# Stacked queries transposed one unit sooner, and a new order of the first maxima, in a two-layer attention and FFN kernel

### Which function is being tuned?

```python
x = x + _L0_xattn_ref(_layernorm(x), ctx_1024, ...)
x = x + _L0_ffn_ref(_layernorm(x), ...)
x = x + _L1_xattn_ref(_layernorm(x), ctx_1024, fside_BxSx2_0, fside_BxSx2_0, ...)   # here
x = x + _L1_ffn_ref(_layernorm(x), ...)

# _L1_xattn_ref
q = (x @ Wq).reshape(b, n, 32, 16)
k, v = jnp.split(ctx @ Wkv, 2, axis=-1)          # both to (b, 512, 32, 16)
q, k = apply_axial_rope(q, pos_map), apply_axial_rope(k, ctx_pos_map)
logits = jnp.einsum('bqhd,bkhd->bhqk', q, k) * scale
w = jax.nn.softmax(logits, axis=-1)
attn = jnp.einsum('bhqk,bkhd->bqhd', w, v)
return attn.reshape(b, n, 512) @ Wout + bout
```

### Which lines change?

In each pair of steps the event `S` of the block three ahead stands at the end of the step with the even unit, and no longer at the end of the one with the odd unit. In step 0 the first two score products stand ahead of the maxima product of unit 4. In `START` the maxima products of units 2 and 3 move ahead of parts of the second tile's query products (`QP`, 1), the first row transposition `RO` comes behind `M` of unit 2, `S` of block 2 stands last, the four sums of absolute weights (`TA`, ScalarE) come sooner, and there is one filler matmul (`HOT`) less. No instruction but that filler is added or left out.

```diff
@@ attention_step(u)
-    order = [("M", v, 0), ("QK", u, 0), ("QK", u, 1), ("AV", u - 1, 0)] + rows + [("M", v, 1), ("QK", u, 2), ("QK", u, 3)]
-    order += [("S", block + 3, 0)] if u % 2 else []
+    order = [("QK", u, 0), ("QK", u, 1)] + [("M", v, 0)] if u == 0 else [("M", v, 0), ("QK", u, 0), ("QK", u, 1)]
+    order += [("AV", u - 1, 0)] + rows + [("M", v, 1), ("QK", u, 2), ("QK", u, 3)]
+    order += [("S", block + 3, 0)] if u % 2 == 0 else []
@@ START
-START = [("LV", 2, 1), ("S", 0, 0), ("HOT", 0, 4), ("M", 0, 0), ("M", 0, 1), ("LN", 2, 1), ("TA", 0, 0), ("HOT", 0, 4), ("M", 1, 0), ("S", 1, 0),
-         ("X3T", 1, 0), ("AZ", 0, 0), ("M", 1, 1), ("X3R", 1, 0), ("QP", 1, 0), ("M", 2, 0), ("TA", 0, 1), ("QP", 1, 1)]
-START += [("RO", 0, -1), ("M", 2, 1), ("QP", 1, 2), ("S", 2, 0), ("M", 3, 0), ("TA", 0, 2), ("HOT", 1, 4), ("M", 3, 1), ("TA", 0, 3)]
+START = [("LV", 2, 1), ("S", 0, 0), ("HOT", 0, 4), ("M", 0, 0), ("M", 0, 1), ("LN", 2, 1), ("TA", 0, 0), ("TA", 0, 1), ("HOT", 0, 4), ("M", 1, 0), ("S", 1, 0),
+         ("X3T", 1, 0), ("M", 1, 1), ("AZ", 0, 0), ("TA", 0, 2), ("X3R", 1, 0), ("M", 2, 0), ("QP", 1, 0), ("TA", 0, 3), ("M", 2, 1)]
+START += [("RO", 0, -1), ("QP", 1, 1), ("M", 3, 0), ("QP", 1, 2), ("HOT", 1, 3), ("M", 3, 1), ("S", 2, 0)]
```

### Where does the old version spend its time?

One profiled execution on the slowest core, in us unless ns is written; L12 is line 12 of the kernel. 1 busy time (PEld: TensorE's weight loads), 2 busy tenths in 40 slices (PEclk: granted clock), 3 DMA queues, 4 the chain that ended last, 5 costly groups with the idle time before them and its releaser, 6 DMA issues.

```text
span 202.4 us, 3633 instructions; the slowest of 8 cores (197.3 to 202.4 us)
## 1 busy us (share of the span) xinstructions
PE 178.0 (88%) x1379; PEld 142.8 (71%) x1379; DVE 128.0 (63%) x193; ACT 118.4 (59%) x222; POOL 81.4 (40%) x124
## 2 busy tenths in 40 slices
PE   7969799699999989998989878876978879999864
PEld 6637688499989879886756656665756657787653
DVE  1749947993895599932389862755463727485473
ACT  4255873355959999846153774667373645866210
POOL 2068624999972131501465357081604030000340
PEclk9999789969999999999999996999696969999999
DMA  4999303941365005003320000000000000000003
GB/s 141 201 376 358 134 3 123 322 177 50 162 207 209 0 3 207 0 3 115 101 95 0 2 5 0 5 2 5 0 2 3 2 0 5 2 3 2 3 0 103
DMA packets 4176, 15.84 MB, mean 78 GB/s; under 512 B 448, under 2 KB 1216, under 8 KB 2752
## 3 DMA queue, kind: packets, MB, share of 16 engines
q1 hardware_dynamic: 4160, 15.62, 22.7%
HBM read 15.02 MB, written 0.52 MB: 77 GB/s over the span
## 4 chain that ended last, share of the span: by engine, by line
PE 51%; ACT 13%; POOL 13%; DVE 9%; issue 6%; DMA 5%; SPq 1%; POOLq 0%; ACTq 0%; DVEq 0%
PE banks L396 17%; PE banks L606 9%; PE banks L648 9%; PE banks L633 9%; DMA x<-in_x 5%; POOL kr L1168 4%; POOL rbuf L1160 4%; POOL kr L1165 3%; ACT qst L841 2%; DVE stats L922 2%; ACT qst L840 2%; PE banks L506 2%; ACT w2h L735 2%; POOL x L1239 2%; ACT kst L782 1%
## 5 line engine op out<-in xcount | busy, mean ns | idle before, releaser
L1065 DVE TENSOR_REDUCE nmx<-banks 128x2 f32<-128x1024 f32 x32 | 38.4, 1221 | 20.1 <-PE banks L606 19.6
L860 ACT ACTIVATE wt<-banks 128x512 f32<-128x512 f32 x64 | 34.8, 596 | 23.2 <-PE banks L633 22.5
L606 PE MATMUL banks<-kst,qst 128*128 128x512 f32 x64 | 23.4, 451 | 9.0 <-ACT qst L841 8.9
L633 PEld LDWEIGHTS banks<-qst,kst 128*128 128x128 f32 x128 | 20.6, 202 | 7.0 <-ACT wt L860 4.1
L633 PE MATMUL banks<-qst,kst 128*128 128x256 f32 x128 | 24.8, 310 | 0.4 <-ACT wt L860 0.4
L396 PE MATMUL banks<-x2h,w1h 128*128 128x256 f32 x64 | 19.1, 298 | 1.9 <-DVE x2l L944 1.9
L648 PE MATMUL banks<-wt,va 128*17 128x128 f32 x512 | 20.4, 308 | 0.3 <-ACT wt L860 0.3
L606 PEld LDWEIGHTS banks<-kst,qst 128*128 128x128 f32 x64 | 10.5, 201 | 12.6 <-ACT qst L841 10.1
L396 PE MATMUL banks<-x2h,w1l 128*128 128x256 f32 x64 | 18.9, 295 | 0.0
L396 PE MATMUL banks<-x2l,w1h 128*128 128x256 f32 x64 | 18.7, 293 | 0.0
L1216 POOL TENSOR_SCALAR nms<-nmx 128x8 fp32r<-128x8 f32 x8 | 1.7, 209 | 41.6 <-DVE nmx L1065 41.6
(11 more groups left out here) (178 smaller groups left out, 405.7 us busy)
## 6 DMA issues: line engine op xcount, KB each, us to landing
w1r<-in_w SPq DMA_DIRECT2D x4, 1024.0 KB, 13.9
w2r<-in_w SPq DMA_DIRECT2D x4, 1024.0 KB, 8.2
wkv<-in_wkv SPq DMA_DIRECT2D x2, 512.0 KB, 9.7
w1r<-in_l_wq SPq DMA_DIRECT2D x1, 1024.0 KB, 4.7
w2r<-in_l_wout SPq DMA_DIRECT2D x1, 1024.0 KB, 5.2
w2r<-in_l_wt SPq DMA_DIRECT2D x1, 1024.0 KB, 5.3
ct<-in_ctx SPq DMA_DIRECT2D x2, 256.0 KB, 4.2
x<-in_x SPq DMA_DIRECT2D x1, 512.0 KB, 10.5
```

The lines of the kernel that those rows point to most:

```text
L606: mm = pe.matmul(bank[b], qst[:, u % RING, n, h, :], kst[:, 2 * q + n, :], start=True, stop=True)
L633: mm = pe.matmul(bank[b][:, pr * 2 * P:(pr + 1) * 2 * P], kst[:, 2 * q + pr, cols(n)], qst[:, u % RING, pr].rearrange("p h n -> p (h n)"), ...
L860: act.activation(wt[:, number % WT_RING, :], bank[SCORE_BANK[number]], ACT.Exp, scale=float(HD) ** -0.5).then_inc(exp_done, 1)
L1065: dve.tensor_reduce(nmx[:, u, 2 * n:2 * n + 2], banks[:, MAX_BANKS[n][0]:MAX_BANKS[n][-1] + 1, :], AX.X, ALU.max, negate=True).then_inc(ma ...
```

### What were the times without the change?

| | before |
|---|---|
| median of three runs | 214.71 us (203.59 to 215.51) |
| the profiled execution's own time | 204.24 us |
| span of the profiled core | 202.4 us |
| spans of the eight cores | 197.3 to 202.4 us |
| mean granted TensorE clock of the cores | 0.949 to 0.982 |
| TensorE busy (matmul) | 178.0 us, 88% |
| VectorE busy | 128.0 us, 63% |
| ScalarE busy | 118.4 us, 59% |
| GpSimd busy | 81.4 us, 40% |

### Did it help?

New time over old: 0.9315, so faster.

The changed kernel took 190.41 us (median of 4 runs, 189.95 to 193.27). The ratio to the kernel before is 0.9315, with a 95% interval of 0.9238 to 0.9392: faster by 6.9%. Two of the four runs of the kernel before took 214.71 and 215.51 us, which is why its median reads 209.81 us; the ratio compares fast runs alone.

What follows compares the result with a forecast made beforehand. TensorE was taken to set the pace in the attention blocks, held up by one wait for the stack copies. 204.2 - 8.6 (waits) + 0.5 (new waits) - 4 (clock) = 192.1 us, stated as 193 us, range 188 to 203.

Steps and rivals of the forecast that it cites:

- TensorE sets the pace, and its one real wait in a block is that for the stack copies: Attention blocks: TensorE busy 7.42 of 9.20 us, standing still 1.71 us for ScalarE's copies of the stacked queries.
- the waits give 8.6 us, less 0.5 us for new short ones: Attention blocks: all five waits for the stack copies go, 8.6 us less; 0.5 us allowed for new short waits.
- the allowance of 0.5 us: Attention blocks: 0.5 us set aside for new short waits, as ScalarE and VectorE have little slack around the score banks.
- the 8.1 us of the forecast: Attention blocks: the 8.6 us of five removed waits, less 0.5 us for new short waits.
- the transposition itself only moves: Attention blocks: the transpositions of the stacked queries, 0.46 us, are moved one unit sooner and not saved.
- the clock falls behind the waits, four times on the slowest core, worth 6 us, of which 4 us come back: Attention blocks: about four clock falls behind waits, some 6 us; most should go without pauses, 4 us counted.
- held 2 us back: Clock term: of some 6 us for the falls only 4 us were counted, as other falls may come.
- The price of 1.6 us for a fall: Attention blocks: 10.80 us at granted clock 0.84 against 9.20 us at 1.00, so 1.6 us for each fall.
- the new order of the start is worth 0, give or take 1 us: Start: one filler less, but the first row copy stands behind one more maximum; 0, give or take 1 us.
- The one cost that the forecast named: Start: the first row copy now stands behind one more maximum on VectorE, within 0, give or take 1 us.
- The strongest way to the other side: TensorE without pauses gets six more falls of 1.6 us, about 205 us, no change; chance of within 2%: 0.07.
- The sum of the terms: Whole kernel: 204.2 - 8.6 + 0.5 - 4 = 192.1 us.

### Why was the prediction right?

The forecast was 193 us, in a range of 188 to 203 us; the kernel took 190.41 us, 6.9% less than before.

**The main cause.** In the kernel before, TensorE ended each block of two units with the transposition of the stacked queries of a later block. The very next instruction, a maxima product, needed these queries copied by ScalarE, and stood still 1.72 us, five times in the attention stretch, 8.6 us in all. Behind most of these pauses (four of five on the slowest core) the granted clock fell to its lower level of 1.2 GHz for a few microseconds, which cost about 1.5 us each time. With the transposition one unit sooner the copy runs below other work of TensorE, and both losses go. With this one line of the change alone the kernel took 189.88 us, a ratio of 0.9305 to the kernel before (204.26 us); with all the rest of the change and without that line it took 203.99 us, a ratio of 0.9993.

**Step: TensorE sets the pace, and its one real wait in a block is that for the stack copies.** Right. A block of 9.1 to 9.2 us at full clock became one of 7.37 us, in which TensorE is busy for 7.33 us.

**Step: the waits give 8.6 us, less 0.5 us for new short ones.** Right in kind; the allowance of 0.5 us was not needed. With the five pauses filled by matmuls of no use, so that only the waits and not the falls were left, the ratio to the kernel before was 0.9734; with the transposition moved alone it was 0.9305. The waits are therefore worth 0.043 of 204.26 us, 8.8 us, against the 8.1 us of the forecast. Each ratio is known to about 0.005, which is 1 us, so the runs do not show that 8.1 us was too little; the traces of the two slowest cores give 8.6 us. The new short waits that the allowance of 0.5 us was meant for did come in the blocks, but were made up for there. The forecast also said that the transposition itself only moves, at full cost; it moved into a place between the two units of a block where TensorE had waited 0.4 us for an exponential. That is worth 0.4 us once, ahead of the first full block; in the later ones a like gap of 0.37 us opened at the head of the block, so that each gained 1.76 us, from 9.13 to 7.37 us.

**Step: the clock falls behind the waits, four times on the slowest core, worth 6 us, of which 4 us come back.** The mechanism was right, the size too small. Seven matmuls of no use in each pause, with order and waits kept, brought 5.4 us, and the granted clock of all eight cores from 118 to 165 us went from 0.85 to 0.93 up to 1.00. The forecast held 2 us back for falls that might come elsewhere; none came in the attention stretch, in that kernel or in the changed one, so on the slowest core all four came back, about 6.1 us. The price of 1.6 us for a fall was a little high: two blocks measured from the same instruction took 9.13 and 10.63 us, 1.5 us apart. The page "TensorE: Matmul & The Clock Gate" of the Trainium skill, section "What's actually happening", says that the clock is set by how busy the engine has been recently. The trace agrees in that each fall in the attention stretch came in a block that opened with a pause of 1.72 us, and that none was left once work filled the pauses.

**Step: the new order of the start is worth 0, give or take 1 us.** Right: its ratio alone was 0.9993, between 0.9945 and 1.0041. The one cost that the forecast named, the first row copy behind one more maximum, shows as a wait of 0.8 us of the first score product for its DMA, but that product starts no later than before.

**The strongest way to the other side** was that a TensorE without pauses would be granted the lower clock more often, and end near 205 us. It did not happen. The kernel with the pauses filled had TensorE busy for 9.10 of each 9.13 us, at a clock of 1.00 in every block.

**The miss that is left.** The sum of the terms was 192.1 us, and the stated value was put at 193 us for the wide spread of the runs before. That correction pointed the wrong way, and so did the 2 us held back of the clock. By the ratios of the runs the clock was worth 5.4 us where 4 stood in the sum, and the waits 8.8 us where 8.1 stood, which covers the distance of 1.7 us from the sum to 190.41 us.

### What carries over to other kernels?

Where an engine waits at a fixed place in every round for a copy that it has itself just made possible, issue the producer one stage sooner, at a place where the engine already waits for something else. Price a pause of TensorE at more than its length when the granted clock in the windows behind it is below 1.00: here 1.72 us of waiting cost 3.2 us where the clock fell (1.72 + 1.5). Whether the clock is lost to pauses or to load can be told cheaply by filling the pauses with matmuls that are thrown away, and leaving all waits in place.

### What did the runs show of the hardware?

A pause of 1.72 us was enough for the clock to fall, but not always: in the profiled execution of the kernel before each of the eight cores had five such pauses, and behind them two to four falls, 26 behind 40 pauses in all. Of its four blocks from unit 6 to unit 14, three had a fall on core 6 and two on core 7, with the same program and the same wait. This is two of the blocks of core 7, as windows:

```profile
129.10:138.24 9.14, 7.43 (x95) 5.71 (x96) 5.39 (x7) 5.80 (x11) 4.17 (x10) 1.00 0.01 2
138.24:148.89 10.65, 8.93 (x96) 6.67 (x96) 5.40 (x7) 5.79 (x11) 4.16 (x10) 0.84 0.01 2
```

The work and the waits are the same in both; only the clock differs, 9.14 or 10.65 us. A part of the spread between cores before (197.3 to 202.4 us) follows from this: core 7, with two falls, had the shortest span, core 6, with four, the longest. Two falls are 3.1 of the 5.1 us between them; by the other 2.0 us core 6 was already behind at its first stack transposition (100.15 against 98.19 us). What decides whether a given pause makes the clock fall was not tried and stays open, as is whether a shorter one would.
